# A diffusion-style block (AdaLN, latent attention, gated recurrence) on eight cores: one-off work in other slots, first transfers in another order, other fillers

**Profiler page.** How to read it: one execution, slowest core, us unless ns; L and a number is a source line. 1 busy time by engine, 2 the same in 40 slices (tenths; PEclk the granted TensorE clock), 3 DMA queues, 4 the chain that set the end, 5 groups by cost and what they waited for, 6 DMA issues and landing times.

```text
span 141.9 us, 3275 instructions; the slowest of 8 cores (137.6 to 141.9 us)
## 1 busy us (share of the span) xinstructions
PE 120.1 (85%) x1212; PEld 93.6 (66%) x1212; DVE 89.8 (63%) x352; ACT 56.7 (40%) x120; POOL 48.0 (34%) x45
## 2 busy tenths in 40 slices
PE   7398985988897978998996799999899979897880
PEld 2065663856565676696695389788687868785640
DVE  6657459168876978857968983968836250537023
ACT  2111253343212663564563365544445554520121
POOL 8491653928566175175080600500100010011000
PEclk9955599999869997799999689999999999999855
DMA  4993078939587853632732704360000000000002
GB/s 116 219 302 124 2 227 181 300 99 248 158 198 215 168 173 134 136 146 75 156 138 83 155 2 152 94 133 5 3 7 0 7 0 2 5 0 0 5 0 76
DMA packets 8145, 15.04 MB, mean 106 GB/s; under 512 B 896, under 2 KB 1600, under 8 KB 8128
## 3 DMA queue, kind: packets, MB, share of 16 engines
q1 hardware_dynamic: 7552, 13.27, 34.5%
q10 hardware_dynamic: 576, 1.55, 4.2%
HBM read 10.30 MB, written 4.46 MB: 104 GB/s over the span
## 4 chain that ended last, share of the span: by engine, by line
PE 55%; DVE 23%; DMA 12%; issue 4%; ACT 3%; SPq 1%; POOL 0%; DVEq 0%
PE psM L747 17%; PE psA L747 10%; PE psB L747 9%; PE psY L747 8%; DVE psA L506 5%; DMA Kst<-scratch 5%; DMA W<-w 4%; PE psG L894 3%; DMA scratch<-Kn 3%; PE psG L747 2%; DVE xn L609 2%; DVE bias_rest L600 2%; PE psM L757 2%; DVE Qn L495 1%; ACT Qn L362 1%
## 5 line engine op out<-in xcount | busy, mean ns | idle before, releaser
L506 DVE CUSTOM_DVE_ANT_0 psA<-psA,causal_a 128x256 f32<-128x256 f32 x64 | 35.5, 565 | 12.2 <-PE psA L747 11.6
L747 PE MATMUL psA<-Kst,Qst 96*128 96x256 f32 x64 | 27.2, 453 | 6.3 <-DVE bm L506 5.7
L380 ACT ACTIVATE P<-psB 128x512 f32<-128x512 f32 x40 | 23.8, 597 | 20.6 <-PE psB L747 20.6
L747 PE MATMUL psB<-Qst,Kst 98*128 98x256 f32 (+3 forms) x128 | 25.3, 311 | 0.0
L747 PEld LDWEIGHTS psB<-Qst,Kst 98*128 98x128 f32 x128 | 19.4, 197 | 3.1 <-issue 2.5
L294 POOL TENSOR_TENSOR Qst<-Qn,W 96x1024 fp32r<-96x1024 f32 x8 | 15.1, 1892 | 15.4 <-PE psB L747 12.5
L747 PEld LDWEIGHTS psA<-Kst,Qst 96*128 96x128 f32 x64 | 12.8, 206 | 10.5 <-DVE bm L506 8.7
L272 POOL TENSOR_TENSOR rstd<-varp,expo 128x4 f32<-128x4 f32 x8 | 8.1, 1013 | 25.4 <-DVE varp L485 25.4
L302 POOL TENSOR_TENSOR rstd<-varp,expo 128x1 f32<-128x1 f32 (+1 forms) x5 | 2.8, 569 | 40.7 <-DVE varp L552 40.7
L747 PE MATMUL psM<-share 128*128 128x384 bf16 (+2 forms) x46 | 13.9, 330 | 0.0
L747 PE MATMUL psM<-hT,WK 128*128 128x512 f32 x16 | 11.7, 825 | 1.1 <-ACT hT L340 1.1
(11 more groups left out here) (133 smaller groups left out, 192.3 us busy)
## 6 DMA issues: line engine op xcount, KB each, us to landing
Kst<-scratch SPq DMA_DIRECT2D x24, 256.0 KB, 4.2
scratch<-Kn SPq DMA_DIRECT2D x8, 512.0 KB, 4.0
X<-xk SPq DMA_DIRECT2D x8, 256.0 KB, 5.0
W<-w ACTq DMA_DIRECT2D x1, 768.0 KB, 10.3
W<-w ACTq DMA_DIRECT2D x1, 384.0 KB, 5.2
XO<-xo SPq DMA_DIRECT2D x1, 256.0 KB, 5.4
out<-XO SPq DMA_DIRECT2D x2, 128.0 KB, 1.8
W<-w ACTq DMA_DIRECT2D x1, 199.0 KB, 4.2
```

Of the source, the lines that this page charges most:

```text
L380: act.activation(P[b % 2][:, i], psB[:, (B_ITEMS * b + i) % 2], ACT.Exp, scale=SCALE)\
L506: dve.tensor_tensor_reduce(o, o, causal_a[:, 512 - n:512], 1.0, LOWEST, ALU.add, ALU.max, bm[:, b % 2, i:i + 1]).then_inc(S["a_reduced"], 1)
L747: return pe.matmul(o, l, r, start=start, stop=stop)
```

**Starting point.**

- median of 3 runs: 143.31 us (142.07 to 144.12)
- profiled execution, its own time: 143.76 us
- its span, slowest core (core 6): 141.9 us
- spans of all cores: 137.6 to 141.9 us
- mean granted clock, core 6 / the others: 0.899 / 0.926 to 0.941
- PE, DVE, ACT, POOL busy: 85%, 63%, 40%, 34%
- chain that ended last: PE 55%, DVE 23%, DMA 12%
- GpSimd's four fills of two rows of Kst: 1.03 to 4.58 us and 7.46 to 11.09 us
- one-off bias work on VectorE, its operations: 0.31, 0.42; 0.79, 0.42, 0.42; 2.35, 0.42 us

**Reference program.**

```
mod = silu(c) @ wmod                      # c [8,128], wmod [128, 6*128] -> sa, ca, ga, sb, cb, gb
ga, gb = sign * max(|.|, 0.25)            # the two gates
h = layernorm(x) * (1 + ca) + sa          # x [8, 512, 128]
# attention, 16 heads of 8, KV latent of 64, causal, softmax(q k / sqrt(8)):
#   q = h W_dq^T W_uq^T, c_kv = h W_dkv^T
#   k_eff = W_dq^T W_uq^T W_uk, v_eff = W_uv^T W_o^T
x = x + ga * attention(h)
h = layernorm(x) * (1 + cb) + sb
# recurrence over the 8 batches, state s [64 rows of this core, 128]:
for t in range(8):
    f, i = sigmoid(h_t wf^T + s uf^T + bf), sigmoid(h_t wi^T + s ui^T + bi)
    g = tanh(h_t wc^T + s uc^T + bc)
    s = f * s + i * g
x = x + gb * tanh(h wo^T + s uo^T + bo)   # all in f32
```

**Patch.**

- LOADS: the modulation weights come in two transfers (two of six columns blocks first, on ScalarE's queue with w_a; the other four, the masks and the recurrence's weights on SyncE's queue, among the first batches of x). The own tokens XO are loaded in slot 0, not -3.
- The rows of -1 in Kst[2] and Kst[3] are copied by two transfers from Kst[0] in slot -1, where GpSimd filled them before.
- set_state and the first bias piece move to the end of slot -3, the other two bias pieces to the end of slot -2.
- The broadcast of the gates (16 matmuls for each gate, and a ScalarE copy) moves from slot -3 to slots 0 and 1, one gate in each, through psG.
- One filler of 512 columns fewer ahead of the first weights; one after W_uv x W_oT, one after W_uk x A_T, two after the first modulations; three more behind the transposes in slots -4 and -3.

```diff
--- before.py
+++ after.py
@@ -62,7 +62,10 @@
     AT[_name] = (_n, _n + _width)
     _n += _width
 W_COLS = _n
-LOADS = (("W_uk", "in_c"), ("wmod", "wmod"), ("causal_a", "causal_b"), ("wfT", "bias"))
+MOD_FIRST = 2
+LOADS = {"w_a": (AT["W_uk"][0], AT["in_c"][1]), "w_mod": (AT["wmod"][0], AT["wmod"][0] + MOD_FIRST * C),
+         "w_mod2": (AT["wmod"][0] + MOD_FIRST * C, AT["wmod"][1]), "w_causal": (AT["causal_a"][0], AT["causal_b"][1]),
+         "w_rest": (AT["wfT"][0], AT["bias"][1])}
 
 
 def build(nc, xk, xo, w64, w128, scratch, out):
@@ -141,8 +144,8 @@
         psG = ps("psG", [128, 512])
         psM = ps("psM", [128, 2, 512])
 
-        names = """w64_in w_a w_mod w_causal w_rest xo_in set_v set_values set_mm th_done silu_done mod_made mod_done
-            gcol_done gate_made gate_done consts ones_rows ones_ready state_set bias_done
+        names = """w64_in w_a w_mod w_mod2 w_causal w_rest xo_in set_v set_values set_mm th_done silu_done mod_made mod_done
+            gcol_done gate_made gate_done consts ones_rows ones_in ones_ready state_set bias_done
             stat1 var1 rstd1 centred1 xn0 xn1 turned1 h_done k_made k_high k_low q_made q_high q_low q_stacked
             v_made v_copied ones_set
             a_ready a_reduced mx_turned mx_high mx_low b_ready exp_done pv_done y_copied
@@ -211,10 +214,19 @@
 
         @block.sync
         def _(sp):
+            def load(name):
+
+                c0, c1 = LOADS[name]
+                sp.dma_start(W[:, c0:c1], w128[:, c0:c1]).then_inc(S[name], 16)
+
             sp.dma_start(X[:, 0], xk[0]).then_inc(x_in[0], 16)
             sp.dma_start(W64[:, :], w64).then_inc(S["w64_in"], 16)
-            for b in range(1, 3):
+            sp.dma_start(X[:, 1], xk[1]).then_inc(x_in[1], 16)
+            load("w_mod2")
+            load("w_causal")
+            for b in range(2, 4):
                 sp.dma_start(X[:, b], xk[b]).then_inc(x_in[b], 16)
+            load("w_rest")
 
             def keys_out(b):
 
@@ -246,9 +258,14 @@
                         .then_inc(m_in[b % 2], 16)
 
             for s in SLOTS:
-                if has(s + 7) and s + 7 >= 3:
+                if has(s + 7) and s + 7 >= 4:
                     sp.dma_start(X[:, s + 7], xk[s + 7]).then_inc(x_in[s + 7], 16)
-                if s == -3:
+                if s == -1:
+                    sp.wait_ge(S["ones_rows"], 1)
+                    for i in range(2, KBUF):
+                        sp.dma_start(Kst[i][STACK:STACK + MAX_ROWS].bitcast(f32),
+                                     Kst[0][STACK:STACK + MAX_ROWS].bitcast(f32)).then_inc(S["ones_in"], 16)
+                if s == 0:
                     sp.dma_start(XO[:, :, :], xo).then_inc(S["xo_in"], 16)
                 if has(s + 3):
                     keys_in(s + 3)
@@ -309,8 +326,6 @@
 
             ones_rows(0, 2)
             power(0)
-            pool.wait_ge(S["rstd1"], 1)
-            ones_rows(2, 4)
             for s in SLOTS:
                 if has(s + 3):
                     stack_queries(s + 3)
@@ -323,8 +338,8 @@
 
         @block.scalar
         def _(act):
-            for name, (first, last) in zip(("w_a", "w_mod", "w_causal", "w_rest"), LOADS):
-                c0, c1 = AT[first][0], AT[last][1]
+            for name in ("w_a", "w_mod"):
+                c0, c1 = LOADS[name]
                 act.dma_start(W[:, c0:c1], w128[:, c0:c1]).then_inc(S[name], 16)
             act.wait_ge(S["w_a"], 16)
             act.activation(th[:, :], w("cT"), ACT.Tanh, scale=0.5).then_inc(S["th_done"], 1)
@@ -441,11 +456,10 @@
                     gate_act(2 * gk)
                 if has(s):
                     exp(s, 4)
-                if s == -3:
-                    for j in range(2):
-                        act.wait_ge(S["gate_made"], j + 1)
-                        act.activation(gate[:, j], psB[:, j].rearrange("p (k c) -> p k c", k=PAIRS), ACT.Copy)\
-                            .then_inc(S["gate_done"], 1)
+                if s in (0, 1):
+                    act.wait_ge(S["gate_made"], s + 1)
+                    act.activation(gate[:, s], psG[:, :].rearrange("p (k c) -> p k c", k=PAIRS), ACT.Copy)\
+                        .then_inc(S["gate_done"], 1)
             exp(B - 1, 0)
             exp(B - 1, 1)
             modulate2(2)
@@ -715,10 +729,12 @@
                     modulation(1)
                     residual_gates()
                     masks()
-                if s == -1:
+                if s == -3:
                     set_state()
-                if 0 <= s < 3:
-                    split_biases(s)
+                    split_biases(0)
+                if s == -2:
+                    split_biases(1)
+                    split_biases(2)
             norm_apply2(2)
             invert(3)
             scale(3)
@@ -806,9 +822,10 @@
             def scores(b, i):
                 n = B_ITEMS * b + i
                 if i == 0:
-                    pe.wait_ge(S["ones_rows"], min(b + 1, KBUF))
+                    pe.wait_ge(S["ones_rows"], min(b + 1, 2))
+                    if b > 1:
+                        pe.wait_ge(S["ones_in"], 16 * (KBUF - 2))
                     pe.wait_ge(m_in[b % 2], 16 * MAX_ROWS * (b // 2 + 1))
-                    pe.wait_ge(S["gate_done"], 2)
                 if n > 1:
                     pe.wait_ge(S["exp_done"], n - 1)
                 for kb, g, c0 in SEGMENTS[i]:
@@ -926,7 +943,7 @@
                     keep_clock(psM[:, 1], columns)
 
             pe.wait_ge(S["ones_ready"], 2)
-            for _ in range(10):
+            for _ in range(9):
                 keep_clock_early(512)
 
             pe.wait_ge(S["w64_in"], 16)
@@ -934,8 +951,10 @@
             mm(psA[:, 1, 0:C], W_uqT, W_dq).then_inc(S["set_mm"], 1)
             pe.wait_ge(S["w_a"], 16)
             mm(psB[0:KVL, 1, C:2 * C], w("W_uv"), w("W_oT")).then_inc(S["set_mm"], 1)
+            keep_clock_early(512)
             pe.wait_ge(S["set_v"], SET_A)
             mm(psB[0:KVL, 0, 0:C], w("W_uk"), A_T[:, :]).then_inc(S["set_mm"], 1)
+            keep_clock_early(512)
             pe.wait_ge(S["set_values"], 1)
             mm(psB[:, 1, 0:C], W_dkv, VE[:, :]).then_inc(S["set_mm"], 1)
 
@@ -948,19 +967,22 @@
             pe.wait_ge(S["w_mod"], 16)
             pe.wait_ge(S["silu_done"], 1)
             modulations(0, 2)
+            for _ in range(2):
+                keep_clock_early(512)
             pe.wait_ge(S["set_v"], SET_KE)
             mm(psB[:, 0, C:2 * C], W_dkv, KE[:, :]).then_inc(S["set_mm"], 1)
 
-            def residual_gates():
+            def residual_gates(j):
 
                 pe.wait_ge(S["gcol_done"], 5)
-                pe.wait_ge(S["set_values"], 2)
-                for j in range(2):
-                    for k in range(PAIRS):
-                        for i in range(2):
-                            last = mm(psB[i * TQ:(i + 1) * TQ, j, k * C:(k + 1) * C],
-                                      gcol[:, j, 2 * k + i:2 * k + i + 1].to_broadcast([128, TQ]), ident)
-                    last.then_inc(S["gate_made"], 1)
+                pe.wait_ge(S["mod_done"], 2)
+                if j == 1:
+                    pe.wait_ge(S["gate_done"], 1)
+                for k in range(PAIRS):
+                    for i in range(2):
+                        last = mm(psG[i * TQ:(i + 1) * TQ, k * C:(k + 1) * C],
+                                  gcol[:, j, 2 * k + i:2 * k + i + 1].to_broadcast([128, TQ]), ident)
+                last.then_inc(S["gate_made"], 1)
 
             def step(s):
                 k, gk = post_of(s), gates_in(s)
@@ -988,6 +1010,9 @@
 
                 if has(s + 4):
                     turn(s + 4)
+                    if s < -2:
+                        for _ in range(3):
+                            keep_clock_early(512)
                 scores_of(0)
                 A(0)
                 A(1)
@@ -1023,6 +1048,8 @@
                 A(5)
                 if gk is not None:
                     finish_gates(2 * gk)
+                if s in (0, 1):
+                    residual_gates(s)
                 A(6)
                 scores_of(4)
                 A(7)
@@ -1078,10 +1105,9 @@
                 step(s)
                 if s == -4:
 
+                    pe.wait_ge(S["w_mod2"], 16)
                     pe.wait_ge(S["mod_done"], 1)
                     modulations(2, 6)
-                if s == -3:
-                    residual_gates()
             last_step()
```

**Predicted.** Bounds: TensorE's list in the setup, the keys' DRAM trip and VectorE in slots -3 to -1, mostly TensorE in slots 0 to 2. 1.0 + 1.2 - 0.7 - 1.3 + 1.5 = 1.7 us gained, plus warm-setup skew: 141.2 us, range 137.8 to 144.2.

**Outcome.** Change in run time: +4.4%.

The changed kernel took 148.75 us (median of 4; 148.17 to 149.63) beside 142.69 us for the kernel before on the same chip: ratio 1.0435, 95% interval 1.0344 to 1.0527, or 6.1 us more. The forecast was 141.2 us, in a range of 137.8 to 144.2. In the profiled execution (its own time 149.63 us) the cores span 139.8 to 147.4 us; the mean over the eight cores went from 139.5 to 143.9 us.

What follows compares the result with a forecast made beforehand.

Steps and rivals of the forecast that it cites:

- setup: Stretch before the slots: fills gone, W64 0.5 us sooner, fillers against a possibly faster clock; in the mean 1 us gained.
- slot -3: Loses 1.97 us of gate matmuls while the keys' transfer loses XO's competition, about 1 us; in parallel, 1.2 us gained.
- slot -1: Starts with about 2.5 us of bias work on VectorE, loses set_state's 0.8 to 1.0, part hides: 0.7 us lost.
- slots 0 and 1: Each gets half of the gates' matmuls, 1 us each on TensorE; 1.3 us lost after idle time.
- slot 2: Loses the 2.36 us bias subtraction on the chain; TensorE had little more than 1 us idle there: 1.5 us gained.
- its only terms on the clock: Setup: clock at 1.0 by about 12 us halves matmuls until 18 us, worth 2.5 to 3 us; one chance in two.
- The other side: Clock stays at 1.2 GHz until 18 us, fillers cost 2 us, slot -1 pays bias work in full: 145.5 us; slower 0.09.

**Why the prediction was wrong.**

The main cause of the 6.1 us is the pair of moves, of VectorE's one-off work and of the gates' broadcasts. With both put back and all else of the change kept, the kernel was 0.48% slower than before instead of 4.35%. Either one put back alone left 2.2%.

Term by term, in the mean of the eight cores of the profiled executions: setup 0.9 us gained (forecast 1.0), slot -3 0.3 gained (1.2), slot -2 2.2 lost (no term), slot -1 2.85 lost (0.7 lost), slots 0 and 1 0.7 lost (1.3 lost), slot 2 and all behind it 0.1 gained (1.5). That is 4.4 us lost, from 139.5 to 143.9 us; the slowest core lost more. A slot here is the stretch from the start of one batch's hidden rows on ScalarE to the next.

**VectorE's work in slots -3 and -2: the step that failed most.** The prediction had no term for set_state and the first bias piece in the place they moved to, the end of slot -3, and so put them at nothing without a reason. It charged slot -1 with 0.7 us: about 2.5 us of bias work, less set_state's 0.8 to 1.0 us, less a part that would hide behind TensorE. Moved alone on the kernel before, this work lengthened slot -2 by 1.74 and slot -1 by 2.84 us and gave back 1.3 us later: 1.6% or 2.3 us slower. Two things were missed.

- In slot -1 almost nothing hides. The two bias pieces stand in front of the first reduction, and behind that in VectorE's fixed list come the statistics, the low part of the maxima and the low part of the keys. The timeline of PE of the changed kernel, core 0, slot -1, shows TensorE waiting for the reduction and for the low part of the maxima; in the kernel before, the same core did not wait for the first and waited 0.47 us for the second:

```profile
42.89 0.39 PE L763 MATMUL psA<-Kst,Qst 96*128 96x256 f32 x1 [1.17 <-DVE bm L520]
...
45.18 1.13 PE L763 MATMUL psM<-WV,hT 128*128 128x128 f32 x8 [1.12 <-DVE mxl L526]
```

  With 23 fillers more, which held the clock at 1.0 on core 0, the slot was still 2.5 us longer there, close to the pieces' 2.78 us from the start of the first to the start of the next reduction (39.52 to 42.30 us).
- set_state's price was read from where it stood (0.83 us for its six scalings) and not from where it went. At the end of slot -3 it runs beside GpSimd's stacking of the queries (1.89 us) and takes 2.85 us. The first reduction of slot -2 then started at 31.17 us on core 0 though its product had begun at 28.42 (timeline of DVE of the changed kernel, core 0):

```profile
27.47 2.85 DVE L688 TENSOR_SCALAR W<-W 128x128 f32<-128x128 f32 x6
...
31.17 0.43 DVE L520 CUSTOM_DVE_ANT_0 psA<-psA,causal_a 128x256 f32<-128x256 f32 x1
```

  The opposite happened to the last bias subtraction: 2.35 us beside GpSimd in its old place, 0.68 us alone in its new one. The Trainium skill's page "GPSIMD Engine Reference", section "1. Specifications", lists GpSimd's SBUF interfaces as shared with VectorE, with contention for VectorE instructions that run in a 2-port mode or have two SBUF inputs. The subtraction has two SBUF inputs, and its durations agree with that; that the scalings run in such a mode no trace shows.

**Slot -3 without the gates' matmuls: 1.2 us were forecast, 0.3 came.** The prediction took TensorE's 1.97 us of matmuls off the path and saw the keys' transfer as the next limit. The next limit was GpSimd's normalising of batch 2. In the kernel before it ended at 27.59 us, only 0.4 us ahead of the gates' matmuls (28.02 us, core 6):

```profile
26.55 1.04 POOL L284 TENSOR_TENSOR xn<-xn,rstd 128x512 f32<-128x512 f32 x1
```

In the changed kernel TensorE waits 1.52 us for it before the transposes (timeline of PE, core 0):

```profile
27.90 0.66 PE L773 MATMUL psM<-W,xn 128*128 128x128 f32 x4 [1.52 <-POOL xn L301]
```

**The idle time in slots -3 and -1 let the clock fall, which the prediction did not price: its only terms on the clock were in the setup.** With the gates' matmuls gone from slot -3, TensorE was busy 48% of the time from 22 to 28 us on the slowest core and the granted clock then fell to 0.5 for some microseconds. In the changed kernel as it stands this is partly hidden, since VectorE's list lengthens slots -2 and -1 anyway: with 23 fillers more in slots -3 and -1 the ratio went from 1.0435 to 1.0297. With VectorE's work put back, slot -2 still took 9.35 us, and 12 fillers in slot -3 brought it to 7.71 us and the time down by 1.5%. In three cores of the changed kernel the clock fell a second time, behind the wait for the bias pieces. These are its three slowest cores: they took 11.97 to 13.23 us for slot -1, the five others 10.61 to 11.02, and the slowest then took 10.85 us for slot 0 where six of the others took 9.27 or 9.28. The Trainium skill's page "TensorE: Matmul & The Clock Gate", section "HAM oscillation — how this bites in real kernels", describes a wait of TensorE after which the next work starts at the low clock. The traces here agree, 1.00 before the hole and 0.50 behind it, though the hole here is not one long wait but waits of 1.57 and 1.52 us with work between them. A fall is not dear everywhere: in the kernel before, three cores stood at 0.50 to 0.59 from 22 to 25 us and their slots -3 and -2 were as long as on core 0, which had 1.00.

**The two losses overlap, so they don't add in a slot.** Slots -3 and -2 together took 16.3 us before, 18.2 with the change, 17.7 with VectorE's work back, 18.1 with the gates back, 17.0 with both back, 15.7 with VectorE's work back and the 12 fillers. Undoing one cause showed the other. With the gates back alone, most of what the mean of the cores won (143.9 to 142.3 us) came later: 0.9 us in slots 0 and 1 and 0.7 us behind slot 2.

**Slot 2: 1.5 us forecast, next to nothing came.** Taking the 2.36 us subtraction from the end of slot 2 was worth what the prediction said, but only where the clock held. From the last batch's hidden rows to the first exponential of slot 4, the stretch in which the subtraction runs, every core of the kernel before took 13.15 us. With VectorE's work alone moved, the two cores at a clock of 1.0 throughout took 11.32 us, 1.8 us less, and the six others, which fell, 12.70 to 14.27. In the changed kernel all eight cores fell there and took 12.79 to 14.18 us, 13.59 in the mean. Busy time by stretch, first the changed kernel, core 4, then the kernel with VectorE's work alone moved, core 0:

```profile
79.00:82.00 3.00, 2.27 (x8) 1.27 (x6) 2.46 (x10) 1.38 (x3) 2.41 (x2) 0.57 0.70 149
82.00:85.00 3.00, 3.00 (x37) 2.10 (x40) 1.11 (x4) 1.09 (x2) 0.00 (x0) 0.50 0.01 3
```

```profile
79.00:82.00 3.00, 1.94 (x12) 1.50 (x13) 2.64 (x13) 1.26 (x2) 1.15 (x2) 1.00 0.87 221
82.00:85.00 3.00, 3.00 (x75) 2.31 (x74) 2.53 (x7) 1.56 (x4) 1.26 (x1) 1.00 0.21 44
```

The clock fell there in most cores of the kernel before too (0.50 to 0.53 for 3 us in five of them), but cost nothing, as TensorE has to wait there for the subtraction anyway (1.62 us on core 0, whose clock held). So what failed is again the clock and not the size of the wait. Why some cores kept it here is open.

**Slots 0 and 1: right in size for the gates.** Forecast 1.3 us lost; with VectorE's work back in its old slots they were 0.55 and 0.61 us longer than before, 1.2 us in all. In the changed kernel they lost only 0.7 us, since set_state and the first bias piece had left these stretches (0.6 us less with VectorE's work alone moved).

**Setup: right in the mean, of little use.** Forecast 1.0 us gained; the start up to the second batch's hidden rows was 0.9 us shorter in the mean of the cores, and 0.3 us on the slowest core (20.68 us, core 0, against 20.95 on the same core before). The way there was another: the weights W64 landed 1.1 us earlier in the mean, not 0.5 (TensorE's first product of them at 6.6 instead of 7.7 us), and the setup's matmuls ran at the full clock in one core only, which had its first hidden rows at 10.35 us where the others had them at 12.69 to 14.54.

**The other side.** The strongest way to a slower kernel was named as a cold setup plus the bias work in full, at 145.5 us. The half on the bias work happened; the half on the setup did not, and what stood in its place, set_state beside GpSimd and the fallen clock behind slots -3 and -1, was not in the text.

What stays open: the effect of the transfers' order, of the fills by transfer and of each setup filler alone was not measured; together they leave 0.1 to 0.8%. It also stays open why the gates' 32 instructions in slot -3 met the full clock in seven cores of the kernel before, in three with both moves undone, and in none with the gates alone put back.

**What to carry to other kernels.**

One-off work moved into a "free" slot is charged at the head of an engine's fixed list: count what stands behind it and who waits for that, and take its duration beside its new neighbours, not where it was. Before taking work off TensorE, or off an engine that it waits for, ask what will end last there next, and whether the work behind the remaining waits will run at the lower clock. When two causes overlap in one stretch, put back each, then both, since each alone understates or hides the other. Check that the stretch that you measure holds the instruction that you moved: a fixed list can run behind the milestone that seems to close its slot.

**What the runs showed of the hardware.**

- Six scalings of 128x128 f32 on VectorE took 0.83 us with GpSimd idle and 2.51 to 2.86 us beside GpSimd's product of 1.89 us; a subtraction of 32x512 took 0.68 us alone and 2.34 us beside the same product.
- The gates' 32 matmul instructions took 1.97 us at a clock of 1.0 and 2.83 to 3.54 us when the clock had fallen for all or part of them. Putting them back after the same waits did not hold the clock in these runs, while 12 fillers of 512 columns placed in the waits did.
